# Layer-norm means from the accumulator of VectorE's residual additions, for six of the eight norms

### What does this kernel compute?

```python
def _layernorm(x, axis=-1, eps=1e-05):
    m = jnp.mean(x, axis=axis, keepdims=True)
    v = jnp.var(x, axis=axis, keepdims=True)
    return (x - m) / jnp.sqrt(v + eps)
...
    x = x + _L0_xattn_ref(_layernorm(x, axis=-1), ctx_4096, L0_xattn_weight)
    x = x + _L0_ffn_ref(_layernorm(x, axis=-1), ...)
    x = x + _L1_xattn_ref(_layernorm(x, axis=-1), ctx_4096, ctx_4096)
    x = x + _L1_ffn_ref(_layernorm(x, axis=-1), ...)
    x = x + _L2_xattn_ref(ctx_4096, ctx_4096, _layernorm(x, axis=-1))
    x = x + _L2_ffn_ref(_layernorm(x, axis=-1), ...)
    x = x + _L3_xattn_ref(_layernorm(x, axis=-1), ctx_4096, ctx_4096, ...)
    x = x + _L3_ffn_ref(_layernorm(x, axis=-1), ...)
```

### What was edited?

For the norms behind x0, f0, x1, f1, x2 and f2 the ScalarE pass that returned the mean is gone. VectorE's addition into the residual takes an accumulator output in its place (tensor_tensor becomes scalar_tensor_tensor in x0, x1 and x2; in the f blocks one addition over a pair of tiles becomes two over one tile each). Behind it VectorE waits for its own addition and multiplies the sum, one column per tile, by -1/512. ScalarE waits for that and makes the pass of squares alone. The first norm (x as loaded) and the one behind x3 keep both passes. The load of one constant now signals the semaphore of the first context load, whose waits count both.

```diff
+        def negated_mean(dve, q, t, n=1):
+            nc.vector.tensor_scalar(mean_at(q, t, n), mean_at(q, t, n), -1.0 / D, None, ALU.mult).then_inc(sem("mean"), n)
+
+        def deviations(act, q, t):
+            s, n = sem("stats"), STAT_OPS * (TILES * q + t)
+            act.wait_ge(sem("mean"), TILES * (q - 1) + t + 1)
+            after(act, s, n)
+            nc.scalar.activation(scratch[:, :], x[:, t, :], ACT.Square, bias=mean_var[:, q % 2, t, 0:1],
+                                 accum_out=mean_var[:, q % 2, t, 1:2]).then_inc(s, STAT_OPS)
...
                     def finish(i, par):
...
-                        nc.vector.scalar_tensor_tensor(xs, ps[:, b:b + 2, :], inv_of[ph], xs, ALU.mult,
-                                                       ALU.add).then_inc(sem(f"{ph}_x"), 2)
+                        for j in range(2):
+                            t = 2 * i + j
+                            nc.vector.scalar_tensor_tensor(x[:, t, :], bk(2 + 4 * par + j), inv_of[ph], x[:, t, :], ALU.mult,
+                                                           ALU.add, accum_out=mean_at(q, t)).then_inc(sem(f"{ph}_x"), 1)
+                        dve.wait_ge(sem(f"{ph}_x"), 2 * i + 2)
+                        negated_mean(dve, q, 2 * i, 2)
...
-                    nc.vector.tensor_tensor(x[:, t, :], x[:, t, :], bk(6 + par), ALU.add).then_inc(sem("x0_x"), 1)
+                    nc.vector.scalar_tensor_tensor(x[:, t, :], bk(6 + par), 1.0, x[:, t, :], ALU.mult, ALU.add,
+                                                   accum_out=mean_at(1, t)).then_inc(sem("x0_x"), 1)
+                    dve.wait_ge(sem("x0_x"), t + 1)
+                    negated_mean(dve, 1, t)
...
-                    nc.vector.tensor_tensor(x[:, t, :], x[:, t, :], spread1[:, par, :], ALU.add).then_inc(sem("x1_x"), 1)
+                    nc.vector.scalar_tensor_tensor(x[:, t, :], spread1[:, par, :], 1.0, x[:, t, :], ALU.mult, ALU.add,
+                                                   accum_out=mean_at(3, t)).then_inc(sem("x1_x"), 1)
+                    dve.wait_ge(sem("x1_x"), 2 * t + 2)
+                    negated_mean(dve, 3, t)
...
-                    stats(act, LNQ[ph] + 1, t)
+                    deviations(act, LNQ[ph] + 1, t)
```

More of the change, by code:

```diff
@@ L161, in stats, with mean_at @@
                                  accum_out=mean_var[:, q % 2, t, 1:2]).then_inc(s, 1)
+        def mean_at(q, t, n=1):
+            return mean_var[:, q % 2, t:t + n, 0]
+        def negated_mean(dve, q, t, n=1):
[6 more added lines that the diff above has]
+                                 accum_out=mean_var[:, q % 2, t, 1:2]).then_inc(s, STAT_OPS)
         def pool_rstd(pool, q, t):
@@ L409, in context_tiles @@
                 for n, (lo, hi) in enumerate(CTX_LOADS):
-                    eng.wait_ge(sem(f"ld_c{n}"), 16)
+                    eng.wait_ge(sem(f"ld_c{n}"), 16 if n else 32)
                     if hi - lo < 4:
@@ L425, in stage @@
                         sp.dma_start(dst, a[f"{f}_{part}"].rearrange("(k p) n -> p k n", p=P)).then_inc(sem(f"ld_w_{f}"), 16)
-                sp.dma_start(pick[:], a["c_pick"]).then_inc(sem("ld_pick"), 16)
+                sp.dma_start(pick[:], a["c_pick"]).then_inc(sem("ld_c0"), 16)
                 for n, (lo, hi) in enumerate(CTX_LOADS):
@@ L797, in ffn @@
                 def ffn(ph, gate, steps, more=None, ahead=None):
+                    q = LNQ[ph] + 1
                     def gates(i):
@@ L805, in finish @@
                         dve.wait_ge(sem(f"{ph}_biased"), 2 * i + 2)
-                        xs = x[:, 2 * i:2 * i + 2, :]
-                        b = 2 + 4 * par
-                        nc.vector.scalar_tensor_tensor(xs, ps[:, b:b + 2, :], inv_of[ph], xs, ALU.mult,
-                                                       ALU.add).then_inc(sem(f"{ph}_x"), 2)
+                        for j in range(2):
[4 more added lines that the diff above has]
+                        negated_mean(dve, q, 2 * i, 2)
                     def body(i, par, _):
@@ L1039, in x2_finish @@
                     dve.wait_ge(sem("x2_out"), t + 1)
-                    nc.vector.tensor_tensor(x[:, t, :], x[:, t, :], bk(4 + par), ALU.add).then_inc(sem("x2_x"), 1)
+                    nc.vector.scalar_tensor_tensor(x[:, t, :], bk(4 + par), 1.0, x[:, t, :], ALU.mult, ALU.add,
+                                                   accum_out=mean_at(5, t)).then_inc(sem("x2_x"), 1)
+                    dve.wait_ge(sem("x2_x"), t + 1)
+                    negated_mean(dve, 5, t)
                 def chan(t, par, pair):
@@ L1601, in _ @@
             def _(pe):
-                pe.wait_ge(sem("ld_pick"), 16)
+                pe.wait_ge(sem("ld_c0"), 32)
                 for t in range(TILES):
```

### Where does the old version spend its time?

One profiled execution on the slowest core, in us unless ns is written; L12 is line 12 of the kernel. 1 busy time (PEld: TensorE's weight loads), 2 busy tenths in 40 slices (PEclk: granted clock), 3 DMA queues, 4 the chain that ended last, 5 costly groups with the idle time before them and its releaser, 6 DMA issues.

```text
span 1234.2 us, 27046 instructions
## 1 busy us (share of the span) xinstructions
PE 1131.4 (92%) x10442; PEld 695.0 (56%) x10442; DVE 816.6 (66%) x1441; ACT 520.2 (42%) x1126; POOL 439.1 (36%) x944
## 2 busy tenths in 40 slices
PE   8499899799997799999999999999979999999997
PEld 2144455566555565566666666666645555555554
DVE  3788775567666677588888888888863353533534
ACT  3865457895557835522223333443551111211110
POOL 0367675434542356853434454545230000000000
PEclk9799999799999999999999999999999999999999
DMA  9600002235003400270000000000000000000000
GB/s 346 191 0 1 1 1 61 86 120 176 1 10 123 134 1 1 68 301 11 11 19 11 11 19 11 11 11 2 28 1 1 1 35 1 34 0 0 35 1 36
DMA packets 31713, 58.94 MB, mean 48 GB/s; under 512 B 4432, under 2 KB 7632, under 8 KB 31504
## 3 DMA queue, kind: packets, MB, share of 16 engines
q1 hardware_dynamic: 31600, 57.35, 13.8%
HBM read 53.14 MB, written 4.19 MB: 46 GB/s over the span
## 4 chain that ended last, share of the span: by engine, by line
PE 60%; DVE 23%; ACT 8%; issue 6%; POOL 2%; DMA 0%; DVEq 0%; POOLq 0%; SPq 0%; ACTq 0%
PE ps L1983 8%; PE ps L1650 7%; PE ps L1968 7%; PE ps L1969 7%; PE ps L1822 5%; PE ps L1806 4%; PE ps L1638 3%; PE ps L1854 3%; DVE work L1126 3%; DVE work L1185 2%; DVE work L1189 2%; PE ps L1846 2%; DVE work L1119 2%; PE ps L1867 2%; PE ps L1679 2%
## 5 line engine op out<-in xcount | busy, mean ns | idle before, releaser
L145 POOL TENSOR_TENSOR held<-ln_const 1x1 f32<-1x1 f32 x304 | 62.8, 207 | 297.6 <-ACT scratch L160 283.9
L1650 PE MATMUL ps<-wide,work 128*128 128x512 f16 (+3 forms) x1152 | 164.0, 300 | 2.9 <-DVE work L793 2.9
L1247 DVE SCALAR_TENSOR_TENSOR wx<-ps,work,wx 128x512 f32<-128x512 f32 x56 | 42.0, 750 | 170.3 <-ACT wx L1593 170.3
L1505 ACT ACTIVATE work<-ps 128x1024 f32<-128x1024 f32 x64 | 65.6, 1024 | 199.2 <-PE ps L1854 199.2
L1593 ACT ACTIVATE wx<-ps,work 128x512 f32<-128x512 f32 x56 | 38.5, 688 | 250.2 <-PE ps L1969 250.2
L1968 PE MATMUL ps<-work,wx 128*128 128x512 f16 x336 | 127.9, 381 | 0.8 <-ACT wo L1582 0.8
L1650 PEld LDWEIGHTS ps<-wide,work 128*128 128x128 f16 x1152 | 89.3, 99 | 68.3 <-DVE work L793 3.6
L1969 PE MATMUL ps<-work,wx 128*128 128x512 f16 x336 | 127.3, 379 | 0.0
L1983 PE MATMUL ps<-down_r,hid_r 128*128 128x512 f32 x448 | 121.9, 414 | 4.8 <-DVE hid_r L1253 4.8
L1822 PE MATMUL ps<-work,wx 128*128 128x128 f16 x1536 | 98.2, 222 | 7.8 <-DVE x L1134 6.0
L1185 DVE TENSOR_REDUCE work<-ps 128x16 f32<-128x1024 f32 x64 | 78.2, 1223 | 37.9 <-PE ps L1846 37.4
(11 more groups left out here) (251 smaller groups left out, 2146.2 us busy)
## 6 DMA issues: line engine op xcount, KB each, us to landing
work<-in_ctxT SPq DMA_DIRECT2D x48, 256.0 KB, 2.7
work<-in_ctx SPq DMA_DIRECT2D x32, 256.0 KB, 2.7
x<-in_x SPq DMA_DIRECT2D x2, 2048.0 KB, 15.9
out<-x SPq DMA_DIRECT2D x16, 256.0 KB, 2.0
wide<-in_gate_t SPq DMA_DIRECT2D x1, 3584.0 KB, 12.7
wide<-in_up_t SPq DMA_DIRECT2D x1, 3584.0 KB, 21.0
wx<-in_ctx SPq DMA_DIRECT2D x3, 1024.0 KB, 10.0
wide<-in_w SPq DMA_DIRECT2D x1, 3072.0 KB, 11.8
```

Source lines behind the costliest of these rows:

```text
L1650: last = nc.tensor.matmul(dst, xs[:, part, k, :], w[ph][:, k, cols], start=k == 0 and part == 0 and w is w_hi, stop=closed and k == KD - 1 ...
```

### What were the times without the change?

| | |
|---|---|
| time, median of 3 runs | 1235.01 us (1232.73 to 1237.64) |
| the profiled execution: its own time | 1236.02 us |
| its span in the trace | 1234.2 us |
| TensorE matmuls busy | 1131.4 us (92%) |
| VectorE busy | 816.6 us (66%) |
| ScalarE busy | 520.2 us (42%) |
| GpSimd busy | 439.1 us (36%) |
| granted TensorE clock, mean | 0.977 of full |
| the mean pass on ScalarE (line 157), 128 times | 80.2 us, and 24.4 us for reading its accumulator |
| the pass of squares (line 160), 128 times | 92.4 us, and 23.9 us for reading its accumulator |

### What was predicted before the run?

The prediction took TensorE to bound most of the span, but ScalarE's chain to bound the second attention block. Its terms, 5.4 + 3 + 3 + 1 - 3 = 9.4 us, were shaded to 8, giving 1227 us, range 1220 to 1235.

### Did it help?

The edit hardly moved the run time (-0.48%).

The changed kernel takes 1228.49 us (median of ten runs, 1226.03 to 1231.44), the kernel before, measured beside it, 1235.07 us. The ratio is 0.9952, with a 95% interval of 0.9938 to 0.9966: 6.6 us faster. The profiled execution spans 1226.7 us, against 1234.2.

A forecast was written before the change was run, and what follows sets the result against it.

The forecast's parts named there:

- The x1 loop: Second attention block: ScalarE's chain loses up to 0.64 us per tile, TensorE limits next; 0.45 us on some twelve tiles, 5.4 us.
- The approach to x1: Before the second attention block: the chain goes through seven mean passes up to GpSimd's scaling of weights; 3 us gained.
- Entry and tail of the third attention block: Channel attention: only entry and tail are on ScalarE's chain, the steady loop goes through other work; 3 us gained.
- The other block changes: Normalisation chains at the block changes other than those into the second and third attention blocks; 1 us gained.
- The expert blocks: TensorE hides VectorE's added work except in the first pairs, where VectorE's gate steps end last; 3 us charged.
- The rival: Three expert blocks: tiny multiplies wait for GpSimd, some 0.6 us on each of 24 pairs; 1237 us, no separate chance given.

### Why was the prediction right, and where its terms were off?

The forecast was 1227 us, faster by 8 us with a range of 1220 to 1235, and the kernel took 1228.49 us. The gain of 6.6 us is 0.48%, so it falls just inside the case "within 0.5%", which had a chance of 0.34, and not in the case "faster by over 0.5%" with 0.60. The main cause of the outcome is the tile loop of the second attention block (x1): ScalarE set its pace at 4.35 us per tile with the mean pass of 0.64 us in it; without that pass TensorE sets it at 3.81 us. With the norm behind this block changed alone the kernel took 1229.26 us against 1235.97 us before, which is as much as the whole change gained; with all the others changed and this one put back it took 1234.34 us, ratio 0.9987 (0.9971 to 1.0003), no measurable gain. That the total came so near is in part luck: the gains at the entries into the second and the third attention block were put too high by some 3 us together, and 1.6 us from a higher TensorE clock, which was not forecast, made up for about half of that.

Term by term:

- **The x1 loop, 5.4 us forecast (0.45 us on twelve tiles).** The mechanism was right, the new limit too. From the start of the second addition to the start of the last, the block is 4.81 us shorter (65.14 to 60.33). The size came near by two errors that cancel: a bound tile gains 0.54 us and not 0.45, but only seven of the fifteen steps from one addition to the next shrink by half a microsecond or more, not twelve. The forecast took TensorE's floor from its busy time, 58.86/16 = 3.68 us per tile, and allowed something above it; the chain shows 3.81 us.
- **The approach to x1, 3 us forecast.** It gave 0.9. This is a term that was mis-sized. GpSimd's long scaling of the weights, for which the tiles behind it wait, started 8.89 us after the end of f0 before and 7.99 us after. The forecast counted seven mean passes; the chain before goes through five up to there (196.46, 202.46, 204.01, 207.99 and 209.54 us), and only the last two, those of the last pair, lie behind f0's last addition. In the changed kernel ScalarE still comes to that pair 3.36 us after this addition (3.33 before), and what shrinks is the way from its first pass to the scaling, from 5.56 to 4.63 us.
- **Entry and tail of the third attention block, 3 us forecast.** 1.85 us measured (73.40 to 71.55 us). Its steady loop stays at 3.40 us per tile, as forecast.
- **The other block changes, 1 us forecast.** f1 became 0.57 us shorter, x0 0.20; the latter is too little to tell from nothing in one trace.
- **The expert blocks, a charge of 3 us forecast.** The place was right, the first pairs of f0, and f0 became 2.11 us longer. But the added work is only 0.41 us per pair; most of the cost is that VectorE, moved by so little, met GpSimd's operations at a worse moment (0.99 and 1.08 us longer waits in one pair). With all three expert blocks put back the kernel took 1223.55 us, so their part costs about 5 us, more than the charge. In the traces x1 is also 2.25 us longer with f0 changed (72.65 us against 70.40 with f0 put back), by a longer hold of one addition and a lower TensorE clock behind it. This can't be laid on f0: with x1 changed alone, f0 as before, x1 took 72.17 us. Why it differs stays open.
- **The rival: tiny multiplies held up by GpSimd in all 24 pairs, 1237 us.** It was the right kind of cost but the wrong instruction. The multiplies took 0.22 us in the mean, not 0.60. What GpSimd held up in f0 were two normalisations and a gate step behind them.
- **Not foreseen: TensorE's clock at the entry into x3.** f2 is 1.86 us shorter, and 1.63 of it is one group of 48 projection matmuls that ran at a higher granted clock (4.47 us before, 2.84 after; shown below). The group took 4.45 to 4.47 us in the kernels with x1 changed alone, with x1 alone put back and with only the semaphore merged, and 2.84 with the expert blocks or f0 put back. What decides it stays open.
- **Not the change's:** 1.58 us behind the last addition of f2. With only the semaphore merged, and every pass kept, 1.53 us went away there. Against it, the trace after starts 2.17 us later, by as much as such starts differ between executions; the merged semaphore alone measured no cost (ratio 0.9989, 0.9974 to 1.0003).

### What carries over to other kernels?

Work taken off an engine pays most surely in the block where that engine sets the pace per tile: of 96 passes left out, the 16 in one block gave as much alone (6.7 us) as the whole change (6.6 us), and how much is read from the next limit in the same loop. Replacing a pass by an accumulator output on an engine that is on the chain elsewhere costs there, so make such a change block by block and keep it where it pays: without the expert blocks it was worth 12 us instead of 7. Where VectorE and GpSimd both work on SBUF, look for long GpSimd operations near the moved work: in f0 a shift of 0.41 us cost 2.07 us more in waits.

### What did the runs show of the hardware?

An accumulator output on VectorE is an instruction of its own: reading it took 77 to 86 ns, and the addition got hardly longer by having it (for 128x512 f32 with both inputs in SBUF 692 ns in the median, before and after; with one in PSUM, in x0 and x2, 691 and 692 ns against 687 and 689 before). On ScalarE the same reading took 187 to 190 ns in the mean of the two passes.

A VectorE operation on SBUF can be held for as long as GpSimd's runs: an addition of 0.69 us took 4.45 us beside GpSimd operations of 4.07 and 0.69 us. The Trainium skill, GPSIMD Engine Reference, section Specifications, lists GpSimd's SBUF interfaces as shared with VectorE, in contention with VectorE instructions that have two SBUF inputs or run in a 2-port performance mode. The trace agrees for two inputs: that addition has both in SBUF, while additions with one input in PSUM that ran beside GpSimd operations of over 1 us stayed at 672 to 692 ns in x0 and 741 to 751 in f0 and f2. The normalisations that were held in f0 have one tensor input; in which mode they ran is not shown.

The same 48 matmuls at the entry into x3 ran at two clocks. The stretches of these matmuls, before and after (columns as in the rows by stretch above):

```profile
506.60:511.10 4.50, 4.48 (x49) 4.43 (x50) 2.45 (x2) 0.80 (x2) 4.42 (x5) 0.62 0.22 62
```

```profile
502.20:505.10 2.90, 2.85 (x49) 2.81 (x50) 2.86 (x3) 0.00 (x0) 2.82 (x4) 1.00 0.31 96
```

4.47 us at a mean granted clock of 0.62, between the levels of 1.2 and 2.4 GHz, and 2.84 us at the full 2.4 GHz. TensorE had waited 1.78 us ahead of them before the change and 1.62 after. With the three expert blocks put back it had waited 1.79 us, and they took 2.84 us all the same, so that wait alone does not decide the clock. In x1 the 21 matmuls behind the held addition ran at a mean of 0.62 (4.55 us) after a wait of 2.98 us, and at the full clock (2.89 us) after 2.32 us in the kernel with f0 put back; with x1 put back the clock was 0.56 after 2.32 us too, so there as well the wait alone does not decide.
